# A chunked recurrence on one core: key rows on ScalarE, GpSimd's products in another order, one transpose for targets and keys

## The edit

ScalarE makes `KHX` in two activations, in place of one GpSimd product. GpSimd's `prepare` is split: `blocks` (`KT2`) runs one chunk ahead instead of two and waits for the gain product (`p`), and `queries` stays two ahead. GpSimd's `out_norm` is moved behind the wait for `gl`. `vq`, the pair of the gradient's variance and the outputs' deviation, is doubled. `TT` and `KN` become two halves of one tensor, so that one transpose of 256 columns replaces two of 128. The rest of the diff follows from that layout.

```diff
--- before.py
+++ after.py
@@ -78,8 +78,8 @@
         X = sb("X", [P, J, NT])
         KP = sb("KP", [P, J, NT])
         QP = sb("QP", [P, J, NT])
-        KN = sb("KN", [P, J, NT])
-        TT = sb("TT", [P, J, NT])
+        TK = sb("TK", [P, J, 2, NT])
+        TT, KN = TK[:, :, 0, :], TK[:, :, 1, :]
         par = sb("par", [P, NPARAM])
         small = sb("small", [P, 512])
         lrh = sb("lrh", [P, NC, B])
@@ -686,8 +686,8 @@
         ZQ = [carve(B, HD) for _ in range(2)]
         SQQ, ZN, ZT = (carve(B, HD) for _ in range(3))
         ss, sz, ssq, sd1 = (carve(B) for _ in range(4))
-        vq = carve(2 * B)
-        var1, sdq = vq[:, 0:B], vq[:, B:2 * B]
+        vq = [carve(2 * B) for _ in range(2)]
+        var1, sdq = [v[:, 0:B] for v in vq], [v[:, B:2 * B] for v in vq]
         lead = carve(2, B)
         sums, cc = carve(2 * B), carve(2, B)
 
@@ -829,11 +829,10 @@
 
                     if past(c, 2):
                         dve.wait_ge(q["khx"], c - 1)
-                    for s, src in enumerate((TT, KN)):
-                        tr = nc.vector.transpose(
-                            TKH[p][:, s, :, :].rearrange("p b d -> p (b d)"),
-                            src.rearrange("p e (b n) -> p b e n", b=B)[:, :, :, ds(c * CS, CS)])
-                    tr.then_inc(q["tkh"], 1)
+                    nc.vector.transpose(
+                        TKH[p].rearrange("p s b d -> p (s b d)"),
+                        TK[:, :, :, :].rearrange("p e s (b n) -> p (s b) e n", b=B)[:, :, :, ds(c * CS, CS)]
+                    ).then_inc(q["tkh"], 1)
 
                 def out_rows(c, p):
 
@@ -849,7 +848,8 @@
 
                 def out_r(c):
                     dve.wait_ge(q["sdq"], c + 1)
-                    nc.vector.reciprocal(sdq, sdq).then_inc(q["rq"], 1)
+                    o = 1 - c % 2
+                    nc.vector.reciprocal(sdq[o], sdq[o]).then_inc(q["rq"], 1)
 
                 def out_turn(c):
 
@@ -885,9 +885,9 @@
                     dve.wait_ge(q["v"], c + 1)
                     if past(c, 3):
                         dve.wait_ge(q["sdq"], c - 2)
-                        nc.vector.reciprocal(vq, vq).then_inc(q["r"], 1)
+                        nc.vector.reciprocal(vq[p], vq[p]).then_inc(q["r"], 1)
                     else:
-                        nc.vector.reciprocal(var1, var1).then_inc(q["r"], 1)
+                        nc.vector.reciprocal(var1[p], var1[p]).then_inc(q["r"], 1)
                     dve.wait_ge(q["ts"], c + 1)
                     dve.wait_ge(q["p"], c + 1)
                     nc.vector.tensor_tensor(YY[:, 0, :, :], PZ, TS, ALU.add).then_inc(q["y"], 1)
@@ -935,7 +935,7 @@
 
             @block.gpsimd
             def _(pool):
-                def prepare(c, p):
+                def blocks(c, p):
 
                     if past(c, 2):
                         pool.wait_ge(q["base"], c - 1)
@@ -943,17 +943,12 @@
                         KT2[p], chunk(KP, c).unsqueeze(2).broadcast_to([P, J * B, E, CS]),
                         ccol("emask_k").unsqueeze(1).unsqueeze(3).broadcast_to([P, J * B, E, CS]),
                         ALU.mult).then_inc(q["kt2"], 1)
+
+                def queries(c, p):
+                    if past(c, 2):
+                        pool.wait_ge(q["base"], c - 1)
                     nc.gpsimd.tensor_copy(R[p].rearrange("p k b n -> p (k b) n")[:, :, HD:HD + CS],
                                           chunk(QP, c)).then_inc(q["qr"], 1)
-
-                def khx(c, p):
-                    pool.wait_ge(q["tkh"], c + 1)
-                    if past(c, 2):
-                        pool.wait_ge(q["upd"], c - 1)
-                    nc.gpsimd.tensor_tensor(
-                        KHX[p], TKH[p][:, 1, :, :].unsqueeze(2).broadcast_to([P, B, E, HD]),
-                        upd_mask.unsqueeze(1).unsqueeze(3).broadcast_to([P, B, E, HD]), ALU.mult
-                    ).then_inc(q["khx"], 1)
 
                 def masks(c, p):
 
@@ -968,30 +963,31 @@
                 def out_norm(c, p):
                     if past(c, 1):
                         pool.wait_ge(q["zt"], c + 0)
-                    nc.gpsimd.tensor_tensor(ZN, ZQ[p], bc(sdq), ALU.mult).then_inc(q["zn"], 1)
+                    nc.gpsimd.tensor_tensor(ZN, ZQ[p], bc(sdq[1 - p]), ALU.mult).then_inc(q["zn"], 1)
 
                 def body(c, p):
+                    if past(c, 1) and not is_last(c):
+                        pool.wait_ge(q["p"], c + 1)
+                        blocks(c + 1, 1 - p)
                     pool.wait_ge(q["r"], c + 1)
-                    nc.gpsimd.tensor_tensor(lead[:, 0, :], var1, lrh[:, ds(c, 1), :].squeeze(1), ALU.mult
+                    nc.gpsimd.tensor_tensor(lead[:, 0, :], var1[p], lrh[:, ds(c, 1), :].squeeze(1), ALU.mult
                                             ).then_inc(q["u"], 1)
                     pool.wait_ge(q["u"], c + 1)
-                    nc.gpsimd.tensor_tensor(lead[:, 1, :], var1, lead[:, 0, :], ALU.mult).then_inc(q["u2"], 1)
+                    nc.gpsimd.tensor_tensor(lead[:, 1, :], var1[p], lead[:, 0, :], ALU.mult).then_inc(q["u2"], 1)
                     pool.wait_ge(q["y"], c + 1)
                     nc.gpsimd.tensor_tensor(YL, YY[:, 0, :, :], bc(lead[:, 0, :]), ALU.mult).then_inc(q["yl"], 1)
+                    pool.wait_ge(q["gl"], c + 1)
                     if past(c, 3):
                         out_norm(c - 3, 1 - p)
-                    pool.wait_ge(q["gl"], c + 1)
                     if not is_last(c):
                         masks(c + 1, 1 - p)
                     if not near_end(c):
-                        prepare(c + 2, p)
-                    if not is_last(c):
-                        khx(c + 1, 1 - p)
-
-                prepare(0, 0)
-                prepare(1, 1)
+                        queries(c + 2, p)
+
+                for c in range(2):
+                    blocks(c, c)
+                    queries(c, c)
                 masks(0, 0)
-                khx(0, 0)
                 run_chunks(pool, body)
                 for c in (NC - 3, NC - 2, NC - 1):
                     pool.wait_ge(q["rq"], c - NC + 4)
@@ -1009,6 +1005,13 @@
                 def state_b(p):
                     nc.scalar.activation(Bs[p], PS[:, BB, 0:B * HD].rearrange("p (b d) -> p b d", b=B),
                                          ACT.Copy).then_inc(q["bcopy"], 1)
+
+                def khx(c, p):
+                    act.wait_ge(q["tkh"], c + 1)
+                    for e in range(E):
+                        kx = nc.scalar.activation(KHX[p][:, :, e, :], TKH[p][:, 1, :, :], ACT.Copy,
+                                                  scale=upd_mask[:, e:e + 1])
+                    kx.then_inc(q["khx"], 1)
 
                 def next_k(c, p):
 
@@ -1037,11 +1040,11 @@
                     act.wait_ge(q["zq"], c + 1)
                     nc.scalar.activation(SQQ, ZQ[p], ACT.Square).then_inc(q["sqq"], 1)
 
-                def out_sd(c):
+                def out_sd(c, p):
                     act.wait_ge(q["ssq"], c + 1)
-                    if past(c, 1):
-                        act.wait_ge(q["zn"], c + 0)
-                    nc.scalar.activation(sdq, ssq, ACT.Sqrt, bias=eps6, scale=1.0 / HD).then_inc(q["sdq"], 1)
+                    if past(c, 2):
+                        act.wait_ge(q["zn"], c - 1)
+                    nc.scalar.activation(sdq[1 - p], ssq, ACT.Sqrt, bias=eps6, scale=1.0 / HD).then_inc(q["sdq"], 1)
 
                 def out_store(c):
                     act.wait_ge(q["zt"], c + 1)
@@ -1056,18 +1059,19 @@
                     nc.scalar.activation(sd1, ss, ACT.Sqrt, bias=eps6, scale=1.0 / HD).then_inc(q["sd"], 1)
                     if past(c, 1):
                         act.wait_ge(q["u2"], c + 0)
-                    nc.scalar.activation(var1, ss, ACT.Identity, bias=eps6, scale=1.0 / HD).then_inc(q["v"], 1)
+                    nc.scalar.activation(var1[p], ss, ACT.Identity, bias=eps6, scale=1.0 / HD).then_inc(q["v"], 1)
                     if past(c, 1):
                         act.wait_ge(q["upd"], c + 0)
                         state_w(1 - p).then_inc(q["wcopy"], 1)
                         state_b(p)
+                    khx(c, p)
                     if not is_last(c):
                         products(c + 1, 1 - p)
                         qt2(c + 1, 1 - p)
                     if not isinstance(c, int) or c + 3 < NC:
                         next_k(c + 2, p)
                     if past(c, 2):
-                        out_sd(c - 2)
+                        out_sd(c - 2, p)
                     if past(c, 1):
                         out_square(c - 1, 1 - p)
                     if past(c, 4):
...
```

More of the change, by code:

```diff
@@ L1085, in _ @@
                 out_store(NC - 4)
-                out_sd(NC - 2)
+                out_sd(NC - 2, 0)
                 out_square(NC - 1, 1)
                 out_store(NC - 3)
-                out_sd(NC - 1)
+                out_sd(NC - 1, 1)
                 out_store(NC - 2)
@@ L1272, in build @@
```

(4 more changed lines are left out.)

## What the kernel has to compute

```python
def step(carry, inp):
    W1c, b1c = carry
    xq, xk, xv, et = inp
    Z1 = xk @ W1c + b1c
    grad = _ln_l2_bwd(Z1, xv - xk, g, bb)
    Attn1 = jnp.tril(xq @ xk.swapaxes(-1, -2))
    b1_bar = b1c - jnp.tril(et) @ grad
    Z1_bar = xq @ W1c - et * Attn1 @ grad + b1_bar
    last_eta = et[..., -1, :, None]
    W1n = W1c - (last_eta * xk).swapaxes(-1, -2) @ grad
    b1n = b1c - (last_eta * grad).sum(-2, keepdims=True)
    return ((W1n, b1n), xq + _ln(Z1_bar, g, bb, EPS_IN))
```

## The kernel as it stood

| what | value |
|---|---|
| median of the runs | 687.34 us |
| the profiled execution, its time and span | 686.33 us, span 684.4 us |
| busy PE, DVE, ACT, POOL over the span | 523.5, 492.6, 332.1, 376.9 us |
| gain product L870, window 240 to 540 us (DVE, two tensor inputs) | mean 498 ns |
| centering L876, same window (DVE) | mean 551 ns |
| products L893, L896, L906 of the same size (DVE) | mean 290 to 292 ns |
| masks L963, block keys L942, query copy L946, spread keys L953 (POOL) | mean 730, 613, 354, 607 ns |
| ScalarE's idle time ahead of L1031, near 338 us, on TensorE's L751 | 1.11 us |
| start of the masks in two successive chunks | 329.36 and 334.92 us |

### Its profile

One profiled execution on the slowest core, in us unless ns is written; L12 is line 12 of the kernel. 1 busy time (PEld: TensorE's weight loads), 2 busy tenths in 40 slices (PEclk: granted clock), 3 DMA queues, 4 the chain that ended last, 5 costly groups with the idle time before them and its releaser, 6 DMA issues. The chain is left out here.

```text
span 684.4 us, 30685 instructions
## 1 busy us (share of the span) xinstructions
PE 523.5 (76%) x12150; PEld 364.9 (53%) x12150; DVE 492.6 (72%) x1548; ACT 332.1 (49%) x1044; POOL 376.9 (55%) x659
## 2 busy tenths in 40 slices
PE   0399999996488777777777777777777399859997
PEld 0143344434377666666666666666666155435552
DVE  6356767665678989899999989898998357528331
ACT  0434442225255555555555555555555577544432
POOL 0368888775356555566665556655565647321323
PEclk9999999997555555555555555555555699979999
DMA  9101111114800000000000000000000700000113
GB/s 346 45 12 39 41 31 32 31 31 95 185 4 1 0 0 0 0 0 0 0 0 0 0 0 0 0 0 0 0 2 4 273 5 0 1 1 1 62 69 117
DMA packets 9850, 24.55 MB, mean 36 GB/s; under 512 B 1845, under 2 KB 2510, under 8 KB 9550
## 3 DMA queue, kind: packets, MB, share of 16 engines
q1 hardware_dynamic: 9806, 24.01, 11.4%
HBM read 11.42 MB, written 4.19 MB: 23 GB/s over the span
## 5 line engine op out<-in xcount | busy, mean ns | idle before, releaser
L762 PE MATMUL PS<-work 32*32 32x32 f32 x4064 | 85.5, 238 | 73.1 <-DVE work L911 65.4
L762 PEld LDWEIGHTS PS<-work 32*32 32x32 f32 x4064 | 81.2, 152 | 83.5 <-issue 79.5
L963 POOL TENSOR_TENSOR work<-work,mask 128x256 f32<-128x256 f32 x64 | 46.7, 730 | 83.4 <-DVE work L911 71.8
L751 PE MATMUL PS<-work 64*32 64x64 f32 x2048 | 69.5, 308 | 19.9 <-ACT work L1006 16.9
L500 PE MATMUL PS<-X,work 128*128 (+3 forms) x160 | 72.1, 597 | 6.7 <-ACT X L640 6.4
L751 PEld LDWEIGHTS PS<-work 64*32 64x32 f32 x2048 | 55.3, 162 | 27.2 <-issue 25.9
L774 PE MATMUL PS<-work 32*64 32x32 f32 x2016 | 68.4, 292 | 1.1 <-issue 1.1
L1031 ACT ACTIVATE work<-PS,small 128x128 f32<-128x128 f32 x64 | 23.5, 367 | 80.9 <-PE PS L751 80.9
L774 PEld LDWEIGHTS PS<-work 32*64 32x64 f32 x2016 | 59.7, 216 | 5.3 <-issue 1.3
L500 PEld LDWEIGHTS PS<-X,work 128*128 128x128 f32 (+1 forms) x160 | 25.9, 169 | 47.7 <-issue 47.2
L975 POOL TENSOR_TENSOR work<-work,lrh 128x4 f32<-128x4 f32 x64 | 12.9, 202 | 65.5 <-DVE work L888 62.8
(11 more groups left out here) (146 smaller groups left out, 1314.3 us busy)
## 6 DMA issues: line engine op xcount, KB each, us to landing
X<-in_x SPq DMA_DIRECT2D x4, 1024.0 KB, 8.3
KN<-KP SPq DMA_DIRECT2D x64, 64.0 KB, 1.9
X<-QP SPq DMA_DIRECT2D x8, 512.0 KB, 9.4
KN<-in_x SPq DMA_DIRECT2D x4, 1024.0 KB, 8.8
out<-TT SPq DMA_DIRECT2D x16, 256.0 KB, 2.2
work<-in_rope SPq DMA_DIRECT2D x2, 512.0 KB, 9.8
cst<-in_consts SPq DMA_DIRECT2D x1, 289.0 KB, 5.2
work<-in_wk SPq DMA_DIRECT2D x1, 256.0 KB, 11.4
```

The costliest lines, as they stand in the source:

```text
L751: mm = nc.tensor.matmul(PS[HD * a:HD * a + HD, ZB[p], b * ZW:b * ZW + ZW], KT2[p][r:r + 64, k * B + b, :, :].rearrange("p e t -> p (e t)") ...
L762: mm = nc.tensor.matmul(PS[HD * a:HD * a + HD, bank, b * width:b * width + HD], AM[p][HD * a:HD * a + HD, b, part, :, :].rearrange("p e t ...
L963: nc.gpsimd.tensor_tensor(AM[p].rearrange("p b s e t -> p (b s) e t"), S1[p].unsqueeze(2).broadcast_to([P, 2 * B, E, CS]), mask2.rearrange ...
```

## Expected

VectorE is nearly always busy, but GpSimd sets how far it gets. Terms of 0.13 and 0.16 us make 0.29 us ideally, some 0.22 likely, times 64 chunks: 14 us of 687.3, so 673 us, range 664 to 684.

## On the chip

Faster: a run takes 1.5% less time than it did.

The kernel after takes 677.59 us (median, 677.21 to 679.1), against 688.09 us for the kernel before in the same series; the ratio is 0.9848, with a 95% interval of 0.9817 to 0.9879. The profiled execution has a span of 675.3 us.

A forecast was written before the change was run, and what follows sets the result against it.

The forecast's parts named there:

- the coefficient step: VectorE's 8-element step on the path to the gradient: 362 ns should fall to about 200 ns without out_norm beside it, 0.16 us.
- The other term, 0.13 us at the centering: VectorE's centering of Z1 was to end near 337.11 instead of 337.24, with the spread keys off GpSimd's queue.
- the output rows wait for out_norm: Output rows, started at 335.03, now wait until after 335.32, moving Z1 from 335.51 to about 335.6; expected hidden.
- the block keys were made to wait for the gain product: On GpSimd: gain product done near 336.15, query copy to 336.32, then block keys 336.35 to 336.96, centering near 337.11.
- Removing the spread keys from GpSimd: On GpSimd's queue after the gradient: its fourth step, ending at 337.09, was said to set the centering's end at 337.24.
- The spread keys on ScalarE: ScalarE was to make them while it waits 1.11 us for TensorE, so off the path.
- its square of Z1: ScalarE's square, after Z1, was to move to about 336.43; the centering waits longer for block keys, so expected hidden.
- The prediction's losing case: Longer output-row wait delays Z1 and square; late block keys push centering 0.25 us past its old place; near 693 us; slower 0.06.
- The merged transpose: On VectorE, it was to fill slack under TensorE's correction and gain about nothing.

## Looking back

### Why the prediction held in its sum and missed in one of its terms

**The main cause of the gain is the coefficient step.** The kernel went from 688.1 to 677.6 us; the forecast was 673 us, with a range of 664 to 684. GpSimd's product out_norm no longer runs beside VectorE's tiny coefficient step (8 elements per partition, on the path to the gradient), which fell from 362 to 167 ns. The chunk went from 5.56 to 5.38 us, by 0.18 us: 11.5 us over 64 chunks, against 10.5 measured. The prediction gave this term 0.16 us; it is 0.195 us. With out_norm alone put back in its old place the step took 360 ns again, so it is the place of out_norm that shortens it, and not the doubled variance pair, which stayed.

**The other term, 0.13 us at the centering, did not come.** The centering takes the row means off Z1, with two inputs from SBUF. The prediction let the gain product end 0.15 us after the masks, then query copy and block keys follow, and the centering end 0.13 us earlier because one GpSimd product fewer lay in the queue. The centering ended 2.54 us after the gradient before and 2.56 us after it. Two things took the gain. First, the output rows wait for out_norm, which sets Z1 back by 0.06 us; the prediction saw this wait and held it hidden. By it the gain product asks at 1.19 us, where the query copy also starts, and not at 1.14; it loses to the copy and ends at 1.63 us and not at 1.43. With four output buffers, which remove that wait, and loops of four chunks, the gain product ended at 1.43, the centering at 2.36, and the kernel took 667.4 us. Second, the block keys were made to wait for the gain product, so they run from 1.80 to 2.41 us, where the centering asks for its two inputs. The prediction had the gain product over before the query copy ends, so that this wait would cost nothing. With this one wait taken away the kernel took 667.2 us: the wait alone costs 10.4 us, as much as the whole change won.

**That the sum came near was in part luck.** The two terms made 0.29 us, which the prediction cut to 0.22 without naming what would be lost. Measured were 0.195 us at the coefficient step, which is more than forecast, and a loss of 0.02 us at the centering.

**Removing the spread keys from GpSimd brought no gain beside that wait.** The prediction read the queue's length as what sets the centering. Put back on GpSimd behind the query copy, with the rest of the change kept, the spread keys filled the gap, pushed the block keys behind the centering, and the kernel took 664.1 us. With GpSimd's queue of before (masks, block keys, query copy, spread keys) and out_norm at its head it took 671.7 us, 5.9 us less than with the full change. So what counts here is which GpSimd product is running at the moment when VectorE asks, not how many there are. What the removal is worth with the block keys in the same place was not run.

**The spread keys on ScalarE were not quite off the path either.** The prediction put their cost at nothing, since ScalarE waited 1.11 us for TensorE. With them on ScalarE, its square of Z1 starts 1.60 us after the gradient instead of 1.41 in every other chunk; on GpSimd, 1.44 instead of 1.41. The prediction had moved the square to about 1.74 us, a figure that the rows it names do not show; it ends at 1.70 or 1.91. In the full change the block keys hide this. With the wait of the block keys taken away it shows: 5.24 us in place of 5.07 for those chunks.

**The parts of the change do not add up.** The move of out_norm with the doubled pair and the merged transpose, on the old queue, gained 16.6 us (671.7 against 688.3). The change without this move gained 8.3 us (680.1 against 688.4), though the coefficient step took 360 ns again, since the centering then ended at 2.36 us. Both together gained 10.5 us. The prediction's losing case was that the new wait of the output rows pushes the centering back by more than the coefficient step returns. Beside the held block keys it pushed it back by 0.20 us (2.36 to 2.56), against 0.195 returned; on the old queue the centering came 0.21 us earlier in most chunks.

**The merged transpose gains nothing,** as forecast: with two transposes again the kernel took 678.8 us, ratio intervals overlapping. VectorE waits for out_norm just behind it (16.9 us in the window from 240 to 530 us).

The pattern in the rows is that a VectorE step with two SBUF inputs and a GpSimd product do not run side by side. The centering takes 0.28 us free and 0.61 us when the block keys started 0.15 us before it, and ends 0.15 us after them. Beside such products the sums keep 0.27 to 0.29 us, and Z1 and the output rows, with one input from PSUM, 0.25 to 0.29 us. The Trainium skill, "SBUF — State Buffer", section "Who interferes with whom", says that a VectorE instruction with two SBUF inputs contends with a GpSimd instruction that reads SBUF, that the shared ports are an exclusive lock and issue order decides who blocks, and that a VectorE instruction with at most one SBUF input, outside the two-port modes, does not contend. The trace agrees on the first and the last, also for GpSimd's plain copy, beside which the gain product took 0.44 us. On the order it agrees where the starts lie 0.04 us or more apart; where they lie closer the recorded start does not tell who goes first.

### What to carry to other kernels

Where VectorE and GpSimd work beside each other, place GpSimd's products by the moment at which VectorE asks for two SBUF inputs. Here a GpSimd product of 0.61 us that started 0.15 or 0.04 us before such a step cost the step 0.33 or 0.43 us, and one that ended 0.16 us after the request cost 0.03 us. A wait that holds GpSimd back to be out of VectorE's way must be checked at the next two-input step, not only at the one it lets pass. Judge a removal of work by where the remaining work then starts: beside that wait, a GpSimd product put back on the engine bought 13.5 us.

### What the runs showed that was not expected

- A request of VectorE that comes while a GpSimd product runs can go ahead of GpSimd's next product, which is then stretched: the query copy from 0.29 to 0.39 us, the block keys from 0.61 to 0.66 or 0.75 us.
- The margin is small. With the old queue, a start 0.01 us ahead of the block keys or 0.04 us behind them decided between 0.29 and 0.72 us for the gain product, and between chunks of 5.18 and 5.66 us. But with the spread keys back on GpSimd the gain product was recorded 0.01 us ahead of the query copy (337.36 and 337.37 us) and still took 0.44 us. So the recorded starts do not settle who wins within a hundredth of a microsecond.
- One transpose of 256 columns takes 439 ns. Two of 128 took 305 and 270 ns and together kept VectorE for 0.50 us (334.61 to 335.11 us in the kernel before), so that merging saves about 0.06 us of the engine at most.
